# Inverse roots in the attention-sum stage: logarithm and exponential on ScalarE with one refinement, in place of eight integer and product steps on VectorE

**Profiler page.** One profiled execution on the slowest core, in us unless ns is written; L12 is line 12 of the kernel. 1 busy time (PEld: TensorE's weight loads), 2 busy tenths in 40 slices (PEclk: granted clock), 3 DMA queues, 4 the chain that ended last, 5 costly groups with the idle time before them and its releaser, 6 DMA issues. The chain is left out here.

```text
span 1790.5 us, 22146 instructions
## 1 busy us (share of the span) xinstructions
PE 1339.2 (75%) x5621; PEld 790.0 (44%) x5621; DVE 1425.2 (80%) x3038; ACT 839.8 (47%) x1895; POOL 1069.0 (60%) x1054
## 2 busy tenths in 40 slices
PE   5888888888888400899999808858777787777773
PEld 4655666666566200344443507744333333333331
DVE  2899999999999687699999817867777777777765
ACT  1877888778877300344444304543333333333332
POOL 2777777677777200057777760015777777777775
PEclk9999999999999755899999857879888888888886
DMA  2566666666665600012212200012222222222210
GB/s 85 153 192 193 192 191 186 184 189 193 193 185 169 145 10 12 20 42 59 58 52 54 53 21 4 4 33 49 47 48 50 51 52 52 52 52 53 52 35 14
DMA packets 160221, 155.67 MB, mean 87 GB/s; under 512 B 82412, under 2 KB 102427, under 8 KB 160096
## 3 DMA queue, kind: packets, MB, share of 16 engines
q1 hardware_dynamic: 128096, 124.16, 22.3%
q0 software_dynamic: 32000, 30.10, 8.6%
HBM read 70.73 MB, written 73.04 MB: 80 GB/s over the span
## 5 line engine op out<-in xcount | busy, mean ns | idle before, releaser
L436 POOL DMA_INDIRECT dense_pairs<-in_x_dram,gix x400 | 413.8, 1035 | 184.1 <-issue 128.4
L1478 POOL DMA_INDIRECT second_pairs<-x_table,gix x200 | 224.5, 1123 | 205.7 <-POOLq L1254 137.1
L1484 POOL DMA_INDIRECT out_dram<-second_orow,last_rows x200 | 215.3, 1077 | 75.7 <-issue 60.0
L462 PE MATMUL twin<-AC,dense_hb 128*128 128x256 f32 x784 | 194.3, 391 | 60.1 <-DVE dense_hb L614 60.1
L973 POOL DMA_INDIRECT x_table<-first_xr,first_stage x200 | 205.4, 1027 | 54.2 <-issue 51.6
L462 PEld LDWEIGHTS twin<-AC,dense_hb 128*128 128x128 f32 x784 | 142.1, 191 | 89.8 <-DVE dense_hb L614 74.2
L1633 DVE TENSOR_TENSOR_SCAN second_xe<-second_goes,second_xe,twin 64x512 f32<-64x512 bf16 x50 | 64.3, 1286 | 92.6 <-PE twin L1515 92.3
L1515 PE MATMUL twin<-prm,second_pairs 128*128 128x128 f32 x200 | 41.6, 343 | 115.0 <-DMA second_pairs<-x_table,gix 115.0
L967 POOL COPY first_stage<-first_rows 128x4 int32<-128x4 int32 x50 | 10.0, 201 | 196.1 <-POOLq L688 119.5
L454 PE MATMUL bank<-dense_xT,Mblk 128*128 128x512 f32 x196 | 107.0, 628 | 11.4 <-ACT dense_xT L550 11.4
L470 PE MATMUL bank<-prm,dense_xT 128*128 128x128 f32 x784 | 106.2, 278 | 5.3 <-DVE dense_yc L658 2.2
(11 more groups left out here) (274 smaller groups left out, 3494.2 us busy)
## 6 DMA issues: line engine op xcount, KB each, us to landing
dense_rows<-in_x_dram SPq DMA_DIRECT2D x98, 256.0 KB
x_table<-dense_xr SPq DMA_DIRECT2D x98, 256.0 KB, 3.0
out_dram<-dense_orow SPq DMA_DIRECT2D x98, 256.0 KB, 3.5
XT<-dense_turned SPq DMA_DIRECT2D x50, 256.0 KB, 2.6
dense_pairs<-in_x_dram,gix POOLq DMA_INDIRECT x400
target_rows<-first_xr SPq DMA_DIRECT2D x50, 128.0 KB, 2.5
second_pairs<-target_rows SPq DMA_DIRECT2D x50, 128.0 KB, 3.1
second_mask<-mask_rows SPq DMA_DIRECT2D x50, 128.0 KB, 2.8
```

What stands on the lines that cost most here:

```text
L436: pool.indirect_dma_start(out=pairs[b][:, j % 4, F * (j // 4):F * (j // 4) + F], out_offset=None, in_=x, in_offset=bass.IndirectOffsetOnAx ...
L462: last = nc.tensor.matmul(pGC[b][:, j * 256:(j + 1) * 256], hb[b][:, j * 128:(j + 1) * 128], AC[:, :], start=True, stop=True)
L1478: pool.indirect_dma_start(out=pairs[u.off % 4][:, j, 0:F], out_offset=None, in_=x1, in_offset=bass.IndirectOffsetOnAxis(ap=gix[:, 8 * u.of ...
L1484: pool.indirect_dma_start(out=out, out_offset=bass.IndirectOffsetOnAxis(ap=last_rows[:, 4 * u.off + j:4 * u.off + j + 1], axis=0), in_=oro ...
```

**Timings so far.**

- time, median of 3: 1794.29 us (1792.06 to 1795.43)
- profiled execution: 1792.24 us, span 1790.5 us
- busy: PE / DVE / ACT / POOL: 1339.2 / 1425.2 / 839.8 / 1069.0 us
- from 780 to 1060 us, in the stage of the sums: PE 226.93, DVE 241.14, ACT 104.99, POOL 204.25 us busy of 280

**Task.**

```python
agg = jax.ops.segment_sum(msg, dst2, num_segments=n)      # attention sums
gat_out = agg.reshape(n, H * C) + bias
proj = gat_out @ Wp + bp
h = x + jax.nn.elu(proj)
mu = jnp.mean(h, axis=-1, keepdims=True)
var = jnp.mean((h - mu) ** 2, axis=-1, keepdims=True)
out = (h - mu) * jax.lax.rsqrt(var + LN_EPS) * gamma + beta
...
x = _layernorm(x + out, axis=-1)      # (x - m) / sqrt(var + 1e-05)
```

**Patch.** The eight steps of `root_step` and the two additions of eps on VectorE go. ScalarE adds eps, takes the logarithm, the exponential of minus half of it, and half of that one's square; VectorE does one refinement in two instructions, whose result is the negative of the root (so the centred rows are subtracted in place of added). ScalarE loads one set of functions for exponential and logarithm at the start of the stage. The sum of squares is moved ahead of `finish`, and the refinement stands behind the two wide instructions `elu` and `residual`, which were placed among the root steps. TensorE's `centre` waits for ScalarE's sum with eps in place of VectorE's. Two semaphores of GpSimd's staging become one, and the cleared start column becomes a constant.

```diff
             @block.scalar
+                act.add_instruction(mybir.InstLoadActFuncSet(
+                    name=nc.get_next_instruction_name(), engine=mybir.EngineType.Activation, act_func_set_id=EXP_AND_LN))
...
+                def guess_roots(u):
+                    if u.valid(PAIRS):
+                        act.wait_ge(var_made, u.count(1))
+                        atleast(act, roots_made, u.count(0))
+                        nc.scalar.activation(ve[:, 0:8], pR[:, 0:8], ACT.Identity, bias=eps1[:, :])
...
+                    atleast(act, s_made, u.count(0))
+                    sums = s2 if u.count(0) else pR
+                    nc.scalar.activation(ve[:, 8:16], sums[:, 0:8], ACT.Identity, bias=eps1[:, :]).then_inc(ve_made, 1)
+                    act.wait_ge(ve_made, u.count(1))
+                    nc.scalar.activation(ln[:, :], ve[:, :], ACT.Ln).then_inc(ln_made, 1)
+                    act.wait_ge(ln_made, u.count(1))
+                    nc.scalar.activation(guess[:, :], ln[:, :], ACT.Exp, scale=-0.5).then_inc(guess_made, 1)
+                    act.wait_ge(guess_made, u.count(1))
+                    nc.scalar.activation(halved[:, :], guess[:, :], ACT.Square, scale=0.5 ** 0.5).then_inc(halves_made, 1)
...
                     if u.back(1).valid(PAIRS):
                         elu_parts(u.back(1))
+                    if u.back(2).valid(PAIRS + 1):
+                        guess_roots(u.back(2))
...
             @block.vector
-                def add_eps(u):
-                    dve.wait_ge(var_made, u.count(1))
-                    atleast(dve, roots_made, u.count(0))
-                    nc.vector.tensor_scalar(v[:, 0:8], pR[:, 0:8], EPS, None, ALU.add).then_inc(v1_made, 1)
...
-                    root_step(nc, dve, k, v[:, :], w[:, :], ta[:, :], tb[:, :], root_steps, u.count(0), roots_made)
+                def refine_roots(u):
+                    dve.wait_ge(halves_made, u.count(1))
+                    nc.vector.tensor_tensor(off[:, :], ve[:, :], halved[:, :], ALU.mult).then_inc(off_made, 1)
+                    dve.wait_ge(off_made, u.count(1))
+                    atleast(dve, flagged, u.count(-1))
+                    atleast(dve, scaled, u.count(0))
+                    nc.vector.scalar_tensor_tensor(w[:, :], off[:, :], 1.5, guess[:, :], ALU.subtract, ALU.mult)\
+                        .then_inc(roots_made, 1)
...
+                    if u.back(3).valid(PAIRS):
+                        sum_squares(u.back(3))
                     if u.back(4).valid(PAIRS):
                         finish(u.back(4))
-                    if u.back(3).valid(PAIRS):
-                        sum_squares(u.back(3))
-                    if u.back(2).valid(PAIRS):
-                        add_eps(u.back(2))
-                    for k in range(1, ROOT_STEPS + 1):
-                        if has_roots:
-                            root(u.back(2), k)
-                        if k == 3 and u.back(1).valid(PAIRS):
-                            elu(u.back(1))
-                        if k == 6 and u.back(1).valid(PAIRS):
-                            residual(u.back(1))
+                    if u.back(1).valid(PAIRS):
+                        elu(u.back(1))
+                        residual(u.back(1))
+                    if has_roots:
+                        refine_roots(u.back(2))
```

More of the change, by code:

```diff
@@ L902, in gnn @@
             s2 = sbp("s2", [128, 8])
-            v, w, ta, tb = (sbp(n, [128, 16]) for n in ("v", "w", "ta", "tb"))
+            ve, ln, guess, halved, off, w = (sbp(n, [128, 16]) for n in ("ve", "ln", "guess", "halved", "off", "w"))
             wf = sbp("wf", [128, 8])
@@ L911, in gnn @@
             stored = [semp(f"stored{i}") for i in range(2)]
[L912 to L918, removed]
+            (spread_made, z_made, z_used, diff_made, crossed, scanned, xd_copied, e_made, g_made, h_made, hc_made,
+             sq_made, var_made, rows_made, roots_made, scaled, yc_made, squared, s_made, xr_made, staged, flagged,
+             ve_made, ln_made, guess_made, halves_made, off_made) = (
+                semp(n) for n in (
+                    "spread_made", "z_made", "z_used", "diff_made", "crossed", "scanned", "xd_copied", "e_made",
+                    "g_made", "h_made", "hc_made", "sq_made", "var_made", "rows_made", "roots_made", "scaled",
+                    "yc_made", "squared", "s_made", "xr_made", "staged", "flagged", "ve_made", "ln_made",
+                    "guess_made", "halves_made", "off_made"))
             block = ph.enter_context(nc.Block())
@@ L982, in slot @@
                     if u.static() and u.count(0) == 0:
-                        stage_part(u, 0, a_staged)
+                        stage_part(u, 0, staged)
                     u = u.back(4)
@@ L987, in slot @@
                     pool.wait_ge(xr_made, u.count(1))
-                    pool.wait_ge(a_staged, u.count(1))
-                    stage_part(u, 1, b_staged)
+                    pool.wait_ge(staged, 2 * u.count(0) + 1)
+                    stage_part(u, 1, staged)
                     scatter(u, 0)
-                    pool.wait_ge(b_staged, u.count(1))
-                    stage_part(u.back(-1), 0, a_staged)
+                    pool.wait_ge(staged, 2 * u.count(1))
+                    stage_part(u.back(-1), 0, staged)
                     scatter(u, 1)
@@ L1024, in centre @@
                     pe.wait_ge(h_made, u.count(1))
-                    atleast(pe, v1_made, u.count(0))
+                    atleast(pe, ve_made, u.count(0))
                     nc.tensor.matmul(pH[:, :], Cm, hb[:, :], start=True, stop=True).then_inc(hc_made, 1)
@@ L1102, in square_y @@
                     nc.scalar.activation(q2[:, :, :], yc[u.off % 2][:, :, :], ACT.Square, scale=F ** -0.5).then_inc(squared, 1)
+                def guess_roots(u):
[3 more added lines that the diff above has]
+                        nc.scalar.activation(ve[:, 0:8], pR[:, 0:8], ACT.Identity, bias=eps1[:, :])
+                    else:
+                        act.wait_ge(roots_made, u.count(0))
+                        act.wait_ge(s_made, u.count(0))
+                        nc.scalar.activation(ve[:, 0:8], s2[:, :], ACT.Identity, bias=eps1[:, :])
+                    atleast(act, s_made, u.count(0))
[7 more added lines that the diff above has]
+                    nc.scalar.activation(halved[:, :], guess[:, :], ACT.Square, scale=0.5 ** 0.5).then_inc(halves_made, 1)
                 def slot(u):
@@ L1136, in scan @@
                     atleast(dve, crossed, u.count(0) * 2 + (1 - s))
-                    nc.vector.tensor_tensor_scan(ys[b][half, ::-1], mask[b][half, ::-1], pY[b][half, ::-1], start[half, :],
+                    nc.vector.tensor_tensor_scan(ys[b][half, ::-1], mask[b][half, ::-1], pY[b][half, ::-1],
+                                                 start[half, :] if u.count(0) or not s else 0.0,
                                                  ALU.mult, ALU.add).then_inc(scanned, 1)
@@ L1155, in residual @@
                     nc.vector.tensor_tensor(hb[:, :], gb[:, :], xd[u.off % 4][:, :], ALU.add).then_inc(h_made, 1)
-                def add_eps(u):
-                    dve.wait_ge(var_made, u.count(1))
-                    atleast(dve, roots_made, u.count(0))
-                    nc.vector.tensor_scalar(v[:, 0:8], pR[:, 0:8], EPS, None, ALU.add).then_inc(v1_made, 1)
                 def sum_squares(u):
                     dve.wait_ge(squared, u.count(1))
-                    atleast(dve, v2_made, u.count(0))
+                    atleast(dve, ve_made, u.count(1))
                     nc.vector.tensor_reduce(s2[:, :], q2[:, :, :], AX.X, ALU.add).then_inc(s_made, 1)
[L1166 to L1177, removed]
-                    root_step(nc, dve, k, v[:, :], w[:, :], ta[:, :], tb[:, :], root_steps, u.count(0), roots_made)
+                def refine_roots(u):
[6 more added lines that the diff above has]
+                        .then_inc(roots_made, 1)
                 def scale(u):
@@ L1190, in add_scaled @@
                     nc.vector.tensor_tensor(yc[u.off % 2][:, :, :], yb[:, :, :], pC[:, :].rearrange("p (r f) -> p r f", f=F),
-                                            ALU.add).then_inc(yc_made, 1)
+                                            ALU.subtract).then_inc(yc_made, 1)
                 def finish(u):
@@ L1209, in slot @@
                 def slot(u):
[L1210 to L1213, removed]
                     has_roots = u.back(2).valid(PAIRS + 1)
```

**Effect.** Change in run time: -1.4%.

Six runs each on one chip gave 1768.72 us (1763.01 to 1772.66) after and 1792.81 us (1789.24 to 1795.43) before: a ratio of 0.9862, 95% interval 0.9841 to 0.9884, or 24.1 us less. The forecast was 1771 us.

What follows compares the result with a forecast made beforehand. TensorE's 10.97 us of work was to bound each pass at about 11.05 us, down from 11.98 us. Over 25 passes that is 25 x 0.93 = 23 us less, other stages unchanged, giving 1771 us, between 1758 and 1784 us.

Steps and rivals of the forecast that it cites:

- VectorE's pass falls by 1.35 us to 10.6 us: VectorE, per pass: root steps and eps additions cost about 1.76 us, two small steps of about 0.4 us remain.
- ScalarE's five instructions are hidden: ScalarE, per pass: at most 1.45 us in sequence, behind about 2 us of VectorE's wide instructions, with 6 us of room.
- the bound: ScalarE's five small new instructions, at 0.29 and 0.21 us in a later stage, take at most 1.45 us in sequence.
- The rival in which this chain comes too late: ScalarE's five steps delay the flag and next pass, adding 0.3 us per pass net, about 1802 us; slower had chance 0.03.
- TensorE becomes the limit at 10.97 us, so that the pass is 11.05 us: TensorE's own work fills 10.97 us of a pass, so the whole 1.35 us can't be had; pass about 11.05 us.
- close behind: After TensorE as limit of the pass: GpSimd with eight scatters per pass, and the masks' reload, begun after a scan ends.
- 25 passes at 0.93 us, 23 us, and next to nothing from filling and draining: Whole stage: 25 x 0.93 = 23 us less, next to nothing from filling and draining the pipeline, other stages unchanged.

**Why the prediction was right, and where it was not.**

**The main cause.** The change took about 31 us of work from VectorE, and the kernel became 24.1 us faster (1792.81 to 1768.72 us, ratio 0.9862, interval 0.9841 to 0.9884). GpSimd's scatters end the stage of the attention sums. Before, GpSimd waited 23.2 us in that stage, 1.2 us in each of 19 passes (a pass is the work on one of 25 pairs of edge blocks), for rows that VectorE had not finished. After, that wait is gone, and the scatters of 25 pairs run nearly back to back for 271.2 us in place of 293.7 us. The gain is about as large as that wait, and the rest of VectorE's saving is not paid out: with half of the scatters left out of both kernels the same change was worth 32.2 us (1772.87 to 1740.64 us).

**VectorE's pass falls by 1.35 us to 10.6 us: right.** It measured 10.67 and 10.71 us in place of 11.98 us. The sum came from the starts in the timeline: 3.13 us from the second addition of eps to the flag, less two wide instructions that stayed, less two small steps that came. That most of the gain was VectorE's time, and not the new order, was shown by running the eight steps again for nobody in the kernel after: the time went back up to 1785.27 us (0.9973 of the kernel before), and the pass to 11.70 us. That the pass is now VectorE's alone is not shown: with one wide addition fewer on VectorE it stayed at 10.6 us, and VectorE waited for the masks.

**ScalarE's five instructions are hidden: right.** They last 1.31 us, from 921.17 to 922.48 us in one pass after, and VectorE's refinement begins at 923.29 us; the bound was 1.45 us. The steps on ScalarE took 0.22 to 0.30 us each. The rival in which this chain comes too late and makes the kernel slower did not happen: no wait of VectorE for it stands in the profile.

**TensorE becomes the limit at 10.97 us, so that the pass is 11.05 us: wrong.** This is the step that failed. The pass after is 10.7 us, below that limit. The number was busy time in one pass of the slower kernel, and busy time there was no floor for the work: from 790 to 980 us TensorE shows 173.09 us for 698 matmuls before and 188.29 us for 784 after, which is 10.9 and 10.6 us for the 44 matmuls of a pass. Whether TensorE could go below 10.6 us no run shows. The engine that ends the stage was named only as "close behind": GpSimd, at 10.85 us a pair. The page before had its pace, in the rows of the scatters and of the two staging copies per pair:

```profile
L973 POOL DMA_INDIRECT x_table<-first_xr,first_stage x200 | 205.4, 1027 | 54.2 <-issue 51.6
...
L967 POOL COPY first_stage<-first_rows 128x4 int32<-128x4 int32 x50 | 10.0, 201 | 196.1 <-POOLq L688 119.5
```

Busy time of both and the idle time put down to issue, 205.4 + 51.6 + 10.0 us, make 10.7 us for each of 25 pairs; the 8.6 us of GpSimd's busy time in a pass hides it.

**25 passes at 0.93 us, 23 us, and next to nothing from filling and draining: right in size, by errors that cancel.** A pass fell by 1.3 us and not by 0.93 us, which made the forecast too small. But only some 20 of the 25 passes had the full length of 12 us before; the first three took 31.3 us before and 31.9 us after, so that nothing was gained there. The stage also starts with one load of a function table on ScalarE, 1.28 us, that the forecast left out. Together, VectorE's last scan came 25.5 us sooner after the start of the stage (299.7 to 274.3 us), and the last scatter only 20.3 us (345.1 to 324.9 us). So the way from the last scan to the last scatter gave 5 us back: VectorE waits 18 us there for row buffers that the scatters still hold, against 6.9 us before. The remaining 3 us of the profile's 23.3 us lie in stages whose instructions are the same in both kernels, and no run assigns them. In the six profiles, with the same instructions ahead of it, the stage of the sums began between 716.6 and 720.7 us, so 3 us can be chance.

**What stays open.** VectorE had a further 0.6 us a pass taken away, by leaving out one wide addition, and the pass stayed at 10.6 us (1760.2 us, ratio 0.9840, not to be told from 0.9862). The time came back as waits for the reloaded masks, with TensorE showing 42.25 of 42.40 us busy. Whether the masks' reload or TensorE would come next, once GpSimd is relieved, no run separates.

**What to carry to other kernels.**

When work is taken from the busiest engine, look for the engine that waits for it in every pass and add up that wait: here GpSimd's 23.2 us for VectorE's rows was about the size of the gain, and could be read from the waits before anything was changed. Such a wait is only worth something where that engine also ends the stage, which here leaving out half of its scatters showed. An engine that issues transfers needs its pace counted from start to start (1.29 us a scatter), not from its busy share. A busy time cut from a slower kernel is not a floor either. And follow the queue to the end of the stage: time saved in the passes pays only as far as the slowest follower can use it.

**What the runs showed of the hardware.**

In most passes one scatter takes longer. GpSimd's and VectorE's timelines of the kernel after, in two passes:

```profile
812.93 0.98 POOL L974 DMA_INDIRECT x_table<-first_xr,first_stage  x1 [0.30 <-issue]
...
814.08 0.68 DVE L1175 SCALAR_TENSOR_TENSOR first_gb<-first_ex,first_rl 128x512 f32<-128x512 f32 x1
...
814.22 1.40 POOL L974 DMA_INDIRECT x_table<-first_xr,first_stage  x1 [0.30 <-issue]
```

```profile
921.91 0.68 DVE L1175 SCALAR_TENSOR_TENSOR first_gb<-first_ex,first_rl 128x512 f32<-128x512 f32 x1
...
922.00 1.45 POOL L974 DMA_INDIRECT x_table<-first_xr,first_stage  x1 [0.30 <-issue]
```

These two scatters start beside VectorE's ELU instruction, which reads two inputs from SBUF, and take 1.40 and 1.45 us in place of 0.98 us; in the kernel before it is 1.35 us in most passes, at the same instruction. It isn't this instruction alone. In the traces of all six kernels every scatter of more than 1.1 us (24 of 200 before, 22 of 200 after) runs beside a wide instruction of VectorE whose two inputs both lie in SBUF. The scatters that ran beside none of these, 152 before and 128 after, took at most 1.01 us, whatever else VectorE did. Not every scatter beside such an instruction is slowed. The Trainium skill (SBUF — State Buffer, section "Who interferes with whom") says that VectorE and GpSimd share one pair of SBUF ports under an exclusive lock; these rows agree in direction, with some 0.4 us lost, and no run here isolated the lock.

The logarithm and the exponential alternate in 25 passes with no reload of ScalarE's function table. All loads of the kernel after, by line (count, busy, mean ns, idle before):

```profile
L513 ACT ACT_TABLE_LOAD x1 | 1.3, 1283 | 26.2 <-PEq L216 26.2
L1077 ACT ACT_TABLE_LOAD x1 | 1.3, 1283 | 38.6 <-PEq L688 38.6
L1347 ACT ACT_TABLE_LOAD x1 | 1.3, 1283 | 0.0
L1575 ACT ACT_TABLE_LOAD x1 | 1.3, 1283 | 0.3 <-PEq L1262 0.3
```

The one at L1077 is the change's, once at the start of the stage. The Trainium skill (ScalarE: Activation LUTs, section "Table sets: the hidden batching unit") says that both functions lie in one set and need one load; the trace agrees, with a single load of 1.283 us for the stage.
